# Splitting the gate-row copy in two and moving the gate's sigmoid behind the tick's sigmoids, in a two-layer triangle kernel

## The chip, the cores and the metric

The kernel runs on one core of a Trainium2 chip. The metric is the device time of one launch in microseconds (us); the program uses one core, so the slowest core is that core. The kernel before took 919.1 us, the median of three runs (917.87 to 920.25).

## What is computed

Two layers work on x of shape 1 x 256 x 256 x 64. Each normalises over the last axis, makes two gated products `left` and `right`, contracts them over one of the two long axes for each channel, projects the result and adds a residual. The second layer also normalises the contraction's result and multiplies its projection by a gate that is computed from the normalised input; the change is in that last part.

```python
def _L1_conv_ref(pair_repr, ln1_w, ln1_b, left1, left2, right1, right2, ln2_w, ln2_b, out_w, gate):
    residual = pair_repr
    x = _layernorm(pair_repr, ln1_w, ln1_b)
    left = jax.nn.sigmoid(x @ left1) * (x @ left2)
    right = jax.nn.sigmoid(x @ right1) * (x @ right2)
    p = jnp.einsum('nsre,nkre->nske', left, right)
    p = _layernorm(p, ln2_w, ln2_b)
    g = jax.nn.sigmoid(jnp.einsum('nsrz,zy->nsry', x, gate))
    q = jnp.einsum('nrse,ez->nsrz', p, out_w) * g
    return residual + q
```

## The kernel before

The 256 x 256 plane is cut into four quadrants of 128 x 128, and a quadrant into 16 steps of 8 columns. A step m belongs to one of three kinds (`QUADRANTS`, line 46): z (input of the first layer), x (output of the first, input of the second) and p (output of the second layer, m from 128 to 191, base `P_BASE`). Beside the steps run the projections, in half chunks of 8 columns (h): TensorE projects, ScalarE takes a sigmoid, VectorE multiplies and writes the operand of the contraction. The contraction itself runs in units.

The order of the work is written out in a table of ticks (`schedule`, line 123). Each engine, and the DMA queue of SyncE, runs its own loop over the same ticks and does in tick t whatever is due in it; the lags (`P_LAGS`, line 103) say how many ticks after its own tick T a step reaches each of its parts. The engines wait for one another by semaphores alone, so tick t of one engine is not the same time as tick t of another. A step's part that is due is done in the order in which the loop names it, and an engine that waits holds up all that its program has behind.

The p steps run in four stages of 16 ticks. In the first and the second (`"p with chunks"`, lines 156 to 160) a tick holds a p step and two half chunks of projections; between them lie contractions. In the third (`"p in contraction"`) a tick holds a step and a contraction unit, in the fourth (`"p alone"`) only a step. In a tick t of the first two stages

- SyncE's queue (loop at line 709) loads x for the residual of the step three ticks back (`load_x`, L609), stores the output of the step five ticks back (`store_out`, L676), loads a chunk of the projection's input (`load_chunk`, L628) into the slot that TensorE's projections of this same tick have just set free (the wait on `projected`, line 622), and in every second tick loads gate rows for two steps (`load_gate`, L649);
- TensorE (line 1487) does the gate's product of the step of the tick before (`gate_product`, L1483 and L1484), the two half projections (L1388 and L1389), the output projection (`mix`, L1458) and the turning of a step (`turn`, L1432);
- ScalarE (line 1002) takes the gate's sigmoid of the step three ticks back (`gate_out`, L972), the sigmoids of the two halves that TensorE projected in the tick before (`gates`, L915), evacuates the turned step (`turn_out`, L935) and, in every second tick, copies the loaded gate rows into the order of columns that the product reads (`spread_gate`, L981);
- VectorE multiplies the first half (`make`, L1093), takes the statistics of a p step (L1142), multiplies the second half, then scales, normalises and centres (L1242, L1228, L1220);
- GpSimd adds the residual (`add_residual`, L840) and takes the root of the variance (L806, L808).

The gate rows w serve the steps 2w and 2w+1 of the p steps. For w below 16, the first two stages, they land in one buffer (`gchunk`, line 396), so a load waits until the copy of the rows before is done (line 648); for w from 16 on there are two buffers. The copy goes into one of two buffers `gspread`. The names in the trace are those of the memory that is reused: the loaded rows and the even copies are called `xt`, the odd copies `masks`, the gate's product `ps_x`, the gate `words`.

```python
                pe.wait_ge(gate_spread, after(n // 2))
                pe.wait_ge(gate_sig, after(n - 2))
```

These two lines (1479 and 1480) hold up the gate's product: it needs the copied rows, and the gate's sigmoid of two steps before, whose place in PSUM it takes.

Of the kernel before, what the change touches and what calls it, by code (L numbers as in the profile page):

```python
# [8 lines left out]
ACT = mybir.ActivationFunctionType  # L9
# [13 lines left out]
COLS = 8  # L23
# [16 lines left out]
def after(n):  # L40
    return START + 1 + n
# [45 lines left out]
for _k in range(DIRECT, K_END):  # L87
# [15 lines left out]
P_LAGS = dict(stats=0, root=0, centre=0, norm=1, turn=1, turn_out=2, mix=2, spread=-1,  # L103
              gate=1, gate_out=3, scale=3, load=3, residual=4, store=5, gate_load=-3, project=0, gates=1, make=1)
LATE_Z_LAGS = dict(Z_LAGS, norm=3, low=4, turn_x=5, xt=6, col=6, store=7)
# [239 lines left out]
def triangle_layers(nc, x, mask, ln_w, ln_b, W_ap, b_ap, W_ag, b_ag, W_bp, b_bp, W_bg, b_bg,  # L345
# [11 lines left out]
    with ExitStack() as ctx:  # L357
# [189 lines left out]
        def gchunk_of(w):  # L547
            return gchunk if w < CHUNKS else chunk[:, w % 2]
# [36 lines left out]
        def by_group(columns):  # L585
            return columns.rearrange("p (g j r) -> p j g r", g=GROUPS, r=GRP)

        def by_vector(columns):
            return columns.rearrange("p (j g r) -> p j g r", g=GROUPS, r=GRP)
# [5 lines left out]
        def _(sp):  # L595
# [43 lines left out]
            def load_gate(m):  # L639
# [6 lines left out]
                if w == CHUNKS:  # L646
                    sp.wait_ge(projected, after(2 * K_END - 1))
                sp.wait_ge(gate_spread, after(w - 1 if w < CHUNKS else w - 2))
                sp.dma_start(gchunk_of(w).rearrange("p (g j r) -> p g j r", g=GROUPS, r=GRP),  # L649
# [212 lines left out]
        def _(act):  # L862
# [111 lines left out]
            def spread_gate(m):  # L974
                w = (m - P_BASE) // 2
                act.wait_ge(gchunk_landed[w % 2], 16 * (w // 2 + 1))
                act.wait_ge(gate_mm, after(2 * w - 3))
                if w == 1:

                    act.wait_ge(mixed, after(4 * STEPS - 1))  # L980
                a.activation(by_vector(gspread[w % 2]), by_group(gchunk_of(w)), ACT.Copy).then_inc(gate_spread, 1)  # L981

# [19 lines left out]
            for t in range(T_END):  # L1002
# [5 lines left out]
                for m in due("turn_out", t):  # L1008
                    if m >= LAST_BASE:
                        turn_out(m)  # L1010
                for m in due("gate_out", t):
                    gate_out(m)
                if unit and unit[1] % 2 and unit[0] not in VECTOR_MASKS:
# [3 lines left out]
                for h in due_halves("gates", t):  # L1017
                    gates(h)
                if t == 0:
                    prepare_first()  # L1020
# [287 lines left out]
        def _(pe):  # L1308
# [165 lines left out]
            def gate_product(m):  # L1474
                n, h = m - P_BASE, m % 2
                if n < 2:
                    pe.wait_ge(xt_done, after(P_BASE - 1))
                    pe.wait_ge(added, after(4 * STEPS - 1))
                pe.wait_ge(gate_spread, after(n // 2))
                pe.wait_ge(gate_sig, after(n - 2))  # L1480
# [67 lines left out]
```

## Time and profile before

| what | value |
|---|---|
| time of the runs, median and ends | 919.1 us, 917.87 to 920.25 |
| span of the profiled execution | 919.8 us |
| TensorE matmul busy | 793.0 us, 86% of the span |
| TensorE weight load busy | 760.1 us, 83% |
| VectorE busy | 675.5 us, 73% |
| ScalarE busy | 594.6 us, 65% |
| GpSimd busy | 597.2 us, 65% |
| data moved by DMA | 211.89 MB, mean 230 GB/s |

The span runs from the first to the last instruction of one profiled execution; no separate time of that execution is shown, and the span lies within the three runs. The busy shares are means over stages that differ. The stages that matter here are the first p stage (from about 604 to 670 us), the second (704 to 770), the third (805 to 865) and the fourth (868 to the end).

### The profile page before, as it was taken

To read this page: it belongs to the slowest core of one execution; us is meant where nothing else is said; L and a number is where in the kernel's file an instruction comes from. 1 tells how busy PE (TensorE), PEld (TensorE's weight loads), DVE (VectorE), ACT (ScalarE), POOL (GpSimd) and SP (SyncE) were. 2 spreads that over 40 slices of the span, in tenths; PEclk is the share of its full clock that TensorE was granted. 3 is DMA by queue.
4 is the path that set the end of the run, shared out by engine and by line. 5 is a ranking of instruction groups with operands and counts; after the bars stand their busy time and mean duration, and the time that the engine had idled before them with its cause. 6 is when DMAs were issued, how large, how long until landed. Compare 5 with 4: busy or idle time off the path is not lost.

```text
span 919.8 us, 25161 instructions
## 1 busy us (share of the span) xinstructions
PE 793.0 (86%) x9246; PEld 760.1 (83%) x9246; DVE 675.5 (73%) x1967; ACT 594.6 (65%) x816; POOL 597.2 (65%) x581
## 2 busy tenths in 40 slices
PE   3765667798989999799999998999899999999785
PEld 2654656798988998799988887988899989999775
DVE  5999998984998499845677876068834896067695
ACT  3998897476774477435777665377635775367675
POOL 6989996442885088706996665247742776189786
PEclk9999999999999999999999999999999999999999
DMA  4446665889994399678777797669852995966775
GB/s 129 114 120 201 199 202 177 286 301 379 301 325 134 98 277 319 204 233 310 219 211 236 210 297 285 252 179 281 277 183 84 277 299 160 344 215 218 228 258 192
DMA packets 154448, 211.89 MB, mean 230 GB/s; under 512 B 10712, under 2 KB 92888, under 8 KB 152280
## 3 DMA queue, kind: packets, MB, share of 16 engines
q1 hardware_dynamic: 153764, 210.21, 71.4%
q8 instruction: 75, 1.23, 0.5%
q14 instruction: 45, 0.37, 0.1%
q10 hardware_dynamic: 564, 0.08, 0.1%
HBM read 126.37 MB, written 83.89 MB: 229 GB/s over the span
## 4 chain that ended last, share of the span: by engine, by line
PE 38%; DVE 16%; DMA 14%; issue 13%; POOL 8%; ACT 6%; SPq 4%; DVEq 0%; POOLq 0%; ACTq 0%
PE bank L1409 20%; DVE stats L1142 6%; DMA xin<-in_x_dram 5%; PE ps_w L1458 4%; DMA xin<-x 4%; PE ps_t L1432 3%; PE bank L1388 3%; PE bank L1389 2%; POOL rstd L808 2%; POOL xin L840 2%; DMA xt<-xt 2%; POOL words L827 2%; DMA chunk<-xt 2%; DVE rhs L1093 1%; ACT xt L951 1%
## 5 line engine op out<-in xcount | busy, mean ns | idle before, releaser
L1409 PE MATMUL bank<-rhs,lhs 128*128 128x128 f32 x1536 | 226.9, 281 | 13.2 <-issue 4.8
L1409 PEld LDWEIGHTS bank<-rhs,lhs 128*128 128x128 f32 x1536 | 199.9, 196 | 14.8 <-issue 6.3
L808 POOL TENSOR_TENSOR rstd<-var,minus_half 128x8 f32<-128x8 f32 x112 | 198.6, 1773 | 8.8
L806 POOL TENSOR_TENSOR var<-stats,c_eps 128x8 f32<-128x8 f32 x112 | 29.4, 263 | 186.9 <-DVE stats L1142 186.9
L827 POOL TENSOR_TENSOR words<-xin,stats 128x504 f32<-128x504 f32 x128 | 134.3, 1050 | 10.9 <-PE ps_x L1469 6.2
L834 POOL TENSOR_TENSOR words<-words 128x504 bf16<-128x504 f32 x96 | 105.7, 1101 | 53.9 <-DVE words L1228 53.0
L915 ACT ACTIVATE sig<-bank 128x512 f32<-128x512 f32 x192 | 112.8, 609 | 29.7 <-PE bank L1389 28.4
L1142 DVE BATCH_NORM_STATS2 stats<-xin 128x6 f32<-128x128 f32 x512 | 123.1, 286 | 7.7 <-DMA xin<-in_x_dram 7.5
L951 ACT ACTIVATE xt<-ps_x 128x1024 bf16<-128x1024 bf16 x96 | 98.5, 1026 | 44.1 <-PE ps_x L1469 37.2
L840 POOL TENSOR_TENSOR xin<-xin,words 128x512 f32<-128x512 f32 x64 | 88.6, 1384 | 44.5 <-DMA xin<-x 38.7
L1469 PE MATMUL ps_x<-ident_b,words 128*128 128x128 bf16 x1024 | 80.9, 223 | 33.7 <-POOL words L834 31.3
L1458 PE MATMUL ps_w<-w_out,opair 128*128 128x128 f32 x704 | 97.2, 281 | 10.4 <-ACT opair L935 10.4
L1409 PE MATMUL bank<-rhs,quad 128*128 128x128 f32 x512 | 101.3, 280 | 1.3 <-DVE rhs L1087 1.2
L1469 PEld LDWEIGHTS ps_x<-ident_b,words 128*128 128x128 bf16 x1024 | 66.7, 101 | 41.3 <-POOL words L834 37.1
L1228 DVE TENSOR_TENSOR words<-words,rstd 128x504 f32<-128x504 f32 (+1 forms) x112 | 82.4, 736 | 22.4 <-POOL words L827 21.0
L1458 PEld LDWEIGHTS ps_w<-w_out,opair 128*128 128x128 f32 x704 | 86.6, 193 | 12.9 <-ACT opair L935 12.8
L1142 DVE BATCH_NORM_STATS2 stats<-lhs 128x6 f32<-128x128 f32 x192 | 42.3, 282 | 73.2 <-ACT lhs L1000 73.2
L1093 DVE TENSOR_TENSOR rhs<-bank,sig 128x512 f32<-128x512 f32 x96 | 65.4, 682 | 23.1 <-ACT sig L915 23.1
L1409 PEld LDWEIGHTS bank<-rhs,quad 128*128 128x128 f32 x512 | 78.3, 193 | 1.6 <-DVE rhs L1087 1.4
L1388 PE MATMUL bank<-w_both,chunk 128*128 128x128 bf16 x512 | 70.5, 228 | 8.6 <-DVE rhs L1093 3.6
L1388 PE MATMUL bank<-w_rhs,chunk 128*128 128x128 bf16 x512 | 64.5, 221 | 15.1 <-ACT chunk L962 12.8
L1388 PEld LDWEIGHTS bank<-w_both,chunk 128*128 128x128 bf16 x512 | 65.0, 148 | 12.0 <-issue 12.0
(161 smaller groups left out, 2114.8 us busy)
## 6 DMA issues: line engine op xcount, KB each, us to landing
chunk<-xt SPq DMA_DIRECT2D x80, 512.0 KB, 4.7
xin<-in_x_dram SPq DMA_DIRECT2D x128, 256.0 KB, 3.8
xt<-xt SPq DMA_DIRECT2D x64, 512.0 KB, 5.5
x<-xin SPq DMA_DIRECT2D x64, 256.0 KB, 4.3
xin<-x SPq DMA_DIRECT2D x64, 256.0 KB, 4.9
out_dram<-xin SPq DMA_DIRECT2D x64, 256.0 KB, 4.5
spill<-lhs SPq DMA_DIRECT2D x8, 1024.0 KB, 5.9
chunk<-xcol SPq DMA_DIRECT2D x16, 512.0 KB, 5.6
```

Source lines behind the costliest of these rows:

```text
L808: g.tensor_tensor(rstd[:, m % 2], var[:, m % 2], minus_half[:, :], ALU.pow).then_inc(rooted, 1)
L827: g.tensor_tensor(centred_in(m)[:, :, lo:], src[:, :, lo:], stats[:, m % 4, :, 1:2].broadcast_to([P, COLS, C - lo]), ALU.subtract).then_in ...
L834: g.tensor_tensor(parts[:, n, :, 1:, 0], words[:, n, :, 1:], parts[:, n, :, 1:, 1], ALU.subtract).then_inc(low_p, 1)
L840: g.tensor_tensor(xin[:, m % RING], xin[:, m % RING], gt[:, m % 2], ALU.add).then_inc(summed, 1)
L915: a.activation(sig[:, s], v[:, 0:C, :], ACT.Sigmoid).then_inc(gated, 1)
L951: a.activation(dst.rearrange("p g j r -> p j g r"), ps_x[:, place_of_x(m)].rearrange("p j (g r) -> p j g r", r=GRP), ACT.Copy).then_inc(xt ...
L1142: last = v.bn_stats(stats[:, m % 4, c:c + 2, :].rearrange("p a s -> p (a s)"), src)
L1228: v.tensor_tensor(centred_in(m)[:, :, lo:], centred_in(m)[:, :, lo:], root_of(m).unsqueeze(2).broadcast_to([P, COLS, C - lo]), ALU.mult).t ...
L1388: mm(ps[:, n, :], x_vec, w[:, 0, :], start=True, stop=False)
L1409: last = mm(bank[:, n], operand_of(q // 4, "lhs", kh)[:, c, :], operand["rhs"][:, kh, c, :], start=kh == 0, stop=kh == HALVES - 1)
L1458: last = mm(mixed_in(m)[:, 2 * n:2 * n + 2, :], opair_of(m)[:, n, :], w[:, :], start=layer == 1, stop=True, skip_group_check=layer == 0)
L1469: last = nc.tensor.transpose(ps_x[:, place_of_x(m), n, :], parts[:, m % WORDS, n].rearrange("p c a -> p (c a)"), ident_b[:, :])
```

## The change

The copy of gate rows, one ScalarE instruction for two steps, becomes two instructions of half the columns. The half of the even step stays at the end of its tick; the half of the odd step is done one tick later, behind that tick's sigmoids. In ticks that have sigmoids of halves, the gate's sigmoid moves from ahead of them to behind them. The semaphore `gate_spread` now counts halves. The load of gate rows still waits until the whole copy before it is done, and is due two ticks ahead of its step where it was three (in the first, second and fourth p stage; the third keeps three).

```diff
-              gate=1, gate_out=3, scale=3, load=3, residual=4, store=5, gate_load=-3, project=0, gates=1, make=1)
+              gate=1, gate_out=3, scale=3, load=3, residual=4, store=5, gate_load=-2, project=0, gates=1, make=1)
...
-                sp.wait_ge(gate_spread, after(w - 1 if w < CHUNKS else w - 2))
+                sp.wait_ge(gate_spread, after(2 * (w - 1 if w < CHUNKS else w - 2) + 1))
...
             def spread_gate(m):
-                w = (m - P_BASE) // 2
+                w, h = (m - P_BASE) // 2, m % 2
+                js = slice(COLS * h, COLS * (h + 1))
                 act.wait_ge(gchunk_landed[w % 2], 16 * (w // 2 + 1))
-                act.wait_ge(gate_mm, after(2 * w - 3))
+                act.wait_ge(gate_mm, after(m - P_BASE - 4))
...
-                a.activation(by_vector(gspread[w % 2]), by_group(gchunk_of(w)), ACT.Copy).then_inc(gate_spread, 1)
+                a.activation(by_vector(gspread[w % 2])[:, js], by_group(gchunk_of(w))[:, js], ACT.Copy
+                             ).then_inc(gate_spread, 1)
...
-                for m in due("gate_out", t):
-                    gate_out(m)
+                if not due_halves("gates", t):
+                    for m in due("gate_out", t):
+                        gate_out(m)
...
                 for h in due_halves("gates", t):
                     gates(h)
+                if due_halves("gates", t):
+                    for m in due("gate_out", t):
+                        gate_out(m)
+                for m in due("spread", t):
+                    if m % 2:
+                        spread_gate(m)
...
-                pe.wait_ge(gate_spread, after(n // 2))
+                pe.wait_ge(gate_spread, after(n))
```

On SyncE's queue, at the head of the first p stage (L649 are loads of gate rows, L628 loads of chunks, L609 loads of x, L676 stores of the output), the order before:

```order
L649 DMA xt<-xt 128x8x256 x2
L628 DMA chunk<-xt 128x2048 x2
L649 DMA xt<-xt 128x8x256
L628 DMA chunk<-xt 128x2048
L609 DMA xin<-x 128x512
L628 DMA chunk<-xt 128x2048
L649 DMA xt<-xt 128x8x256
L609 DMA xin<-x 128x512
```

and with the change:

```order
L649 DMA xt<-xt 128x8x256
L628 DMA chunk<-xt 128x2048
L649 DMA xt<-xt 128x8x256
L628 DMA chunk<-xt 128x2048 x2
L649 DMA xt<-xt 128x8x256
L609 DMA xin<-x 128x512
L628 DMA chunk<-xt 128x2048
L609 DMA xin<-x 128x512
L628 DMA chunk<-xt 128x2048
L649 DMA xt<-xt 128x8x256
```

Each load of gate rows from w = 1 on stands behind one chunk load more than before: w = 1 behind the first of the stage and w = 2 behind the third, where they stood ahead of the first and behind the second.

On ScalarE, two ticks from the middle of the first p stage (L915 are the sigmoids of halves, L972 the gate's sigmoid, L935 the evacuation of a turned step, L981 or L982 the copy of gate rows), the order before:

```order
L981 ACTIVATE xt<-xt 128x2048
L972 ACTIVATE words<-ps_x 128x512
L915 ACTIVATE sig<-bank 128x512 x2
L935 ACTIVATE opair<-ps_t,ln 128x512
L972 ACTIVATE words<-ps_x 128x512
L915 ACTIVATE sig<-bank 128x512 x2
L935 ACTIVATE opair<-ps_t,ln 128x512
L981 ACTIVATE masks<-xt 128x2048
```

and with the change:

```order
L982 ACTIVATE xt<-xt 128x1024
L915 ACTIVATE sig<-bank 128x512 x2
L972 ACTIVATE words<-ps_x 128x512
L982 ACTIVATE xt<-xt 128x1024
L935 ACTIVATE opair<-ps_t,ln 128x512
L915 ACTIVATE sig<-bank 128x512 x2
L972 ACTIVATE words<-ps_x 128x512
L935 ACTIVATE opair<-ps_t,ln 128x512
L982 ACTIVATE masks<-xt 128x1024
```

The even half is still the last instruction of its tick; the gate's sigmoid and the odd half now follow the two sigmoids of the next tick.

## Rows read from the trace of the kernel before

**Rows 1.** Windows of two ticks each, first p stage: length, busy time by engine, clock, DMA share, GB/s
```profile
620.06:628.49 8.43, 8.12 (x122) 7.90 (x122) 8.22 (x19) 6.09 (x9) 6.08 (x7) 1.00 0.87 264
628.49:638.51 10.02, 8.24 (x122) 7.83 (x122) 7.68 (x19) 6.82 (x10) 7.91 (x7) 1.00 1.01 324
```
**Rows 2.** Timeline of ScalarE in the first p stage: start us, length us, instruction, [idle before]
```profile
633.93 0.60 ACT L972 ACTIVATE words<-ps_x 128x512 f32<-128x512 f32 x1 [1.05 <-POOL xin L840]
634.43 1.08 ACT L915 ACTIVATE sig<-bank 128x512 f32<-128x512 f32 x2
...
640.58 1.90 ACT L981 ACTIVATE masks<-xt 128x2048 bf16<-128x2048 bf16 x1
...
649.62 1.91 ACT L981 ACTIVATE xt<-xt 128x2048 bf16<-128x2048 bf16 x1 [0.49 <-DMA xt<-xt]
```
**Rows 3.** Waits in the first p stage, 604 to 671 us: total us, times, longest
```profile
ACT words L972 <- POOL xin L840: 8.0, 8, 1.5
```
**Rows 4.** Timeline of SyncE's queue in the first p stage: start us, issue us, DMA
```profile
604.46 0.33 SPq L628 DMA_DIRECT2D chunk<-xt  x1
...
611.52 0.32 SPq L628 DMA_DIRECT2D chunk<-xt  x1
...
638.51 0.32 SPq L628 DMA_DIRECT2D chunk<-xt  x1
...
642.37 0.32 SPq L628 DMA_DIRECT2D chunk<-xt  x1
642.74 0.53 SPq L649 DMA_DIRECT2D xt<-xt  x1
...
665.39 0.32 SPq L628 DMA_DIRECT2D chunk<-xt  x1
```
**Rows 5.** What SyncE's queue waited for, 605 to 670 us: total us, times, longest
```profile
SPq L628 <- PE bank L1389: 35.5, 15, 3.8
```
**Rows 6.** Line 649, seven loads each, 601 to 660 us, then 701 to 760 us
```profile
DMA to landing us min/median/max: 4.3/5.9/6.8
...
DMA to landing us min/median/max: 4.1/5.8/7.2
```
**Rows 7.** ScalarE's copies of half the size elsewhere (line 951): min/median/max ns
```profile
L951 ACT ACTIVATE xt<-ps_x x96: 1011/1024/1155, 56.3 to 582.4; 128x1024 bf16<-128x1024 bf16 x96
```
**Rows 8.** Timeline of VectorE, then of TensorE, behind the sigmoid of 634.43 us
```profile
635.05 0.69 DVE L1093 TENSOR_TENSOR rhs<-bank,sig 128x512 f32<-128x512 f32 x1 [2.34 <-ACT sig L915]
...
634.67 0.19 PE L1483 MATMUL ps_x<-w_gate,masks 128*128 128x64 bf16 x1 [0.98 <-ACT words L972]
635.11 0.19 PE L1484 MATMUL ps_x<-w_gate,masks 128*128 128x64 bf16 x1
...
637.29 0.25 PE L1388 MATMUL bank<-w_both,chunk 128*128 128x128 bf16 x1 [0.21 <-DVE rhs L1093]
```
**Rows 9.** Timeline of SyncE's queue, then of ScalarE, in the second p stage
```profile
711.50 0.32 SPq L628 DMA_DIRECT2D chunk<-xt  x1
...
747.33 0.32 SPq L628 DMA_DIRECT2D chunk<-xt  x1
...
751.67 1.09 ACT L915 ACTIVATE sig<-bank 128x512 f32<-128x512 f32 x2
...
760.35 1.08 ACT L915 ACTIVATE sig<-bank 128x512 f32<-128x512 f32 x2
```
**Rows 10.** Windows of the third and the fourth p stage, columns as in rows 1
```profile
805.00:860.00 55.00, 54.73 (x644) 54.52 (x645) 39.40 (x99) 37.29 (x43) 49.27 (x44) 0.97 0.68 221
876.00:905.00 29.00, 23.23 (x306) 20.82 (x304) 27.96 (x118) 23.01 (x27) 24.26 (x22) 1.00 0.75 248
```
**Rows 11.** Fourth p stage: SyncE's queue, ScalarE, then line 649's four loads, 870 to 900 us
```profile
879.68 0.34 SPq L676 DMA_DIRECT2D out_dram<-xin  x1
...
886.58 1.91 ACT L981 ACTIVATE xt<-chunk 128x2048 bf16<-128x2048 bf16 x1
...
DMA to landing us min/median/max: 4.5/4.7/5.2
```

## The prediction

> **What bounds the kernel now.** I read the windows first, two ticks at a time. In the first p stage two ticks take 8.43 us where nothing disturbs them, and TensorE is busy for 8.12 of them; the pair from 628.49 us takes 10.02 us with the same work, and it is one of two such among the six pairs between the chunk loads at 611.52 and 665.39 us [rows 1, 4]. So TensorE sets the pace, and something else adds 1.6 us now and then. The timeline of ScalarE names it: the gate's sigmoid stands idle for 1.05 us until GpSimd has added a residual, the two sigmoids of the halves stand behind it, and VectorE's multiplication, which frees TensorE's banks, waits 2.34 us for them [rows 2, 8]. The waits by line put this at 8.0 us in eight times over the stage [rows 3]. The copy of gate rows takes 1.90 us in one tick of two, and the next one waited 0.49 us for its load, issued at 642.74 us and used at 649.62 us: a lead of 6.9 us [rows 2, 4].
>
> Then I ask when that load is issued. SyncE's queue spends most of its time on the chunk load, which waits for TensorE's projection of the same tick (35.5 us in 15 times) [rows 5]; the load of gate rows follows it by 0.37 us [rows 4]. So this load's time is set by TensorE's tick, not by the copy that frees its buffer.
>
> **The change part by part.**
>
> *The load of gate rows.* With the single buffer it now waits for the odd half of the rows before, and so it is due one tick later: by the order on SyncE's queue it stands behind one more chunk load. The even half is still at the end of its old tick. The lead of 6.9 us shrinks by one tick, half of 8.43, or 4.2 us, to 2.7 us. The loads land in 4.1 to 7.2 us, with medians of 5.9 and 5.8 us [rows 6]. The even half must therefore wait for its load, on ScalarE, with the next tick's sigmoids behind it. What was a loose pipeline becomes a closed ring of two ticks: load, even half, sigmoids, multiplications, projections, chunk load, next load. I add up its length.
>
> - Even half: half of 1.90 is 0.95 us, if nothing is fixed in it; the copies of 1,024 columns from PSUM take 1.02 us [rows 2, 7]. I take 0.95. By the Trainium skill ("ScalarE: Activation LUTs", Rules for kernel authors), an instruction costs about 0.3 us and 0.83 ns an element, an estimate of 1.15 us for a half; the ring would be 0.2 us longer and the sum some 3 us higher. The rows of 1,024 columns lie below that.
> - From the first sigmoid to the chunk load: today 634.43 to 638.51, 4.08 us, in a tick that was held up in just this place [rows 2, 4]. In it VectorE's first multiplication starts 0.62 us after the sigmoid, and the chunk load comes 1.22 us after the second half's projection starts at 637.29 [rows 8]. With the change the gate's sigmoid comes behind both sigmoids. TensorE's gate product, ahead of the projections in its tick, waits for it: two sigmoids at 0.48 us each (1.08 less 0.60), the gate's sigmoid 0.60, then 0.14 to the product (634.67 less the end at 634.53), and 0.5 for the product itself (634.67 to 635.11, and the last matmul's step) [rows 2, 8]. The first half's projection starts 2.2 us after the first sigmoid, the second half's 1.0 us later (an estimate: the 1.22 less the DMA's dispatch), the chunk load 1.22 us after that. This makes 4.4 us.
> - From the chunk load to the gate load: 0.4 us.
> - Landing: between 4.1 and 7.2 us. I take 5.6, a little below the medians, since longer ticks leave a queue in which less is still under way, while the chunk load ahead and the loads of x behind stay.
>
> Together 0.95 + 4.4 + 0.4 + 5.6 = 11.35 us for two ticks, well above 8.43, so the ring sets the pace, not TensorE.
>
> *First p stage.* The first such load (w = 1) goes behind the chunk load of 604.46: 604.46 + 0.4 + 5.6 + 0.95 = 611.4 for the sigmoid, and 4.1 more (no gate's sigmoid is due yet) for the chunk load, 615.5 in place of 611.52: +4.0. Then six turns of the ring, w = 2 to 7, take 68.1 us where 611.52 to 665.39 took 53.9: +14.2. Sum +18.2.
>
> *Second p stage.* The same start, +4.0 at 711.50. Four turns take 45.4 us where 711.50 to 747.33 took 35.8: +9.6, so that this chunk load comes at 760.9. Its gate load (w = 14) gives 760.9 + 0.4 + 5.6 + 0.95 = 767.9 for the sigmoid that was at 751.67 [rows 9]. For w = 15 no chunk load stands ahead any more, and the load goes as soon as the odd half is done: 0.96 + 0.60 + 0.95, or 2.5 us later, at 770.4; with 4.9 us to land (between 4.1 and 5.6, nothing ahead) and the half, the sigmoid comes at 776.2, before at 760.35: +15.8.
>
> *The gate's sigmoid behind the sigmoids.* It takes the wait for GpSimd's residual out of the sigmoids' way; what that was worth is already in the spans I replaced, as they hold the 10.02 us pairs. With the ring in force the loads of x, issued ahead of the stalled tick, have landed when GpSimd wants them, so I count neither a further gain nor a wait. Its cost is the 0.3 us by which 4.4 exceeds 4.08.
>
> *Sixteen extra instructions in the first two stages, sixteen in the later two.* In the third stage the load's lead is unchanged, and TensorE is busy for 54.73 of 55.00 us; in the fourth VectorE is for 27.96 of 29.00 [rows 10]. ScalarE is busy for 37.29 and 23.01 us of these, so it has 18 and 6 us free, which covers them; without that cover they would cost their fixed part, 0.1 us each, 1.6 us. The loads of the fourth stage move behind the next output store, for w = 28 that of 879.68, to about 880.0; the copy at 886.58 leaves 6.5 us, and they land in 4.5 to 5.2 [rows 11]. Zero, with 1.3 us of slack; were that gone, about as much for each of four loads.
>
> Sum: 18.2 + 15.8 = 34.0 us. The profiled execution has a span of 919.8 us, no time of its own beside it, and stands 0.7 us above the median of 919.1. So 953.8 against the span and **953 us** against the median.
>
> **The rivals.**
>
> 1. *The load lands faster.* In stretched ticks it may find the queue empty and land as the fastest did, 4.1 us. That takes 1.5 us from each of 14 loads, 21 us: 932 us. For it: both minima of the row, 4.1 and 4.3 us [rows 6]. Against: the chunk load is 0.4 us ahead and the load of x right behind in every turn, and the medians hold just such loads.
> 2. *No change, or nearly.* The ring costs what the pairs cost today if a load lands in 5.6 - 34/14 = 3.2 us: 919 us. Nothing among 14 rows is that short. By the Trainium skill ("DMA: Bandwidth & Descriptors", Anatomy of one DMA) a DMA takes about 2.0 us and its bytes at 436 GB/s, which for 512 KB is an estimate of 3.2 us, and the time would be just this. The trace disagrees, 4.1 us at least.
> 3. *Faster.* If the gate load were not behind the chunk load's wait and landed in time, then only the two gains would count: the gate's sigmoid no longer holds the halves, and the copy is spread evenly. All pairs would come to 8.43: 53.87 less six of them is 3.3 us, 35.83 less four is 2.1 [rows 4, 9], together 5.4 us, some 914 us. It speaks for it that the waits of rows 2 and 3 are real and that the change takes them off the sigmoids. It decides from a lead of about 5.6 us, the landing, against my 2.7.
> 4. *Slower still.* The gate's product now stands behind a sigmoid that can wait for GpSimd's add and so for a load of x; if the wait of up to 1.5 us [rows 3] came in each of 13 turns, 972 us.
>
> **How the numbers follow.** Forecast 0.70, rival 1 0.14, rival 2 0.03, rival 3 0.06, rival 4 0.07. Within the forecast the landing may be 4.5 to 6.5 us, which over 14 loads is -15 and +13 us: 938 to 966. The range for 8 in 10 takes in rival 1 and leaves out rivals 2 to 4 (0.16): 931 to 967. About 0.3% (2.8 us) is what a measurement of this kernel can tell from no change. Faster by more: 0.06; within: 0.03; slower by more: 0.91.
>
> **What would show it.** Right: in both stages the pairs of ticks take 10.5 to 12 us and TensorE idles about 3 us in each; ScalarE's even halves show idle time for the load of gate rows, 3 us or so each, 14 times; the gate loads follow the first, third, fifth chunk load by 0.4 us; the third and fourth p stage keep their lengths. Wrong: even halves without that idle time, which is rival 3 if pairs are at 8.43, or pairs that are long with ScalarE waiting for GpSimd's add, rival 4. A half copy far from 0.95 us or a landing far from 5.6 would change the size and not the mechanism.

## The result and the profile after

| what | before | after |
|---|---|---|
| time of the runs, median and ends | 919.67 us, 917.87 to 920.29 | 968.04 us, 963.11 to 973.35 |
| ratio to before, with its 95% interval | | 1.0534, 1.0504 to 1.0565 |
| span of the profiled execution | 919.8 us | 967.7 us (its own time 969.58) |
| mean granted clock of TensorE | 0.985 | 0.967 |
| TensorE matmul busy | 793.0 us | 805.5 us |

The kernel is 48 us slower, where 34 had been forecast; 968 lies 1 us above the range. All ratios here and below leave out single slow runs, such as one of 4301.75 us of the kernel before beside experiments 9 and 10, which its median of 918.13 there still counts. Between the two profiled executions the difference of 47.9 us is spread as follows.

| stretch | before | after | difference | forecast |
|---|---|---|---|---|
| first p stage, first to fifteenth chunk load | 604.46 to 665.39: 60.93 | 604.09 to 687.23: 83.14 | +22.2 | +18.2 |
| second p stage, first chunk load to the sigmoid of its last pair | 704.49 to 760.35: 55.86 | 726.64 to 803.45: 76.81 | +20.95 | +15.8 |
| third p stage, first to last quadrant copy | 809.02 to 860.76: 51.74 | 849.58 to 909.22: 59.64 | +7.9 | 0 |
| everything else | 751.3 | 748.1 | -3.2 | 0 |

Two of the 3.2 us given back lie at the head of the third stage: between its first copy of gate rows and its first quadrant copy 3.65 us pass, before 5.71.

**The pairs of ticks.** The windows of the kernel after, with the columns of [rows 1]; the first three answer to [rows 1], the last to [rows 10]:

```profile
616.35:627.35 11.00, 7.96 (x122) 7.65 (x122) 6.70 (x16) 6.60 (x10) 5.17 (x6) 1.00 0.61 192
627.35:639.91 12.56, 9.25 (x121) 8.95 (x121) 8.81 (x23) 6.61 (x10) 7.67 (x7) 0.87 0.66 210
738.17:749.17 11.00, 8.40 (x122) 8.18 (x123) 6.86 (x16) 6.60 (x10) 5.17 (x6) 0.96 0.66 194
...
855.00:903.00 48.00, 42.47 (x496) 41.17 (x492) 33.22 (x79) 28.28 (x38) 38.46 (x34) 1.00 0.56 178
```

A pair has the same 121 or 122 matmuls as before and takes 11.0 to 11.3 us, or 12.4 to 13.2; in the first of these rows TensorE stands idle for 3.0 us. Of the ten such pairs in the two stages the four short ones have a clock of 0.96 or more, the six long ones of 0.92 or less. The DMA engines are busy for 0.61 to 0.72 of a pair, in the two pairs of [rows 1] for 0.87 and 1.01: they are not what is short. The last row is a part of the third stage; from 812 to 860 us, in the kernel before, TensorE was busy throughout.

**The ring.** ScalarE's timeline of the kernel after, two turns of the ring, answers to [rows 2]; the third fence is SyncE's queue, which answers to [rows 4]; the second gives all copies of gate rows (line, xcount: shortest, median, longest ns), and what ScalarE waited for ahead of them:

```profile
622.01 1.06 ACT L982 ACTIVATE xt<-xt 128x1024 bf16<-128x1024 bf16 x1 [3.49 <-DMA xt<-xt]
622.97 1.07 ACT L915 ACTIVATE sig<-bank 128x512 f32<-128x512 f32 x2
...
633.27 1.06 ACT L982 ACTIVATE masks<-xt 128x1024 bf16<-128x1024 bf16 x1 [3.76 <-DMA xt<-xt]
634.24 1.07 ACT L915 ACTIVATE sig<-bank 128x512 f32<-128x512 f32 x2
```

```profile
L982 ACT ACTIVATE xt<-xt x16: 1048/1056/1069, 599.0 to 796.0; 128x1024 bf16<-128x1024 bf16 x16
...
  DMA xt<-xt: 51.3, 13
```

```profile
616.35 0.32 SPq L628 DMA_DIRECT2D chunk<-xt  x1
616.72 0.53 SPq L649 DMA_DIRECT2D xt<-xt  x1
...
627.35 0.32 SPq L628 DMA_DIRECT2D chunk<-xt  x1
627.72 0.53 SPq L649 DMA_DIRECT2D xt<-xt  x1
...
639.91 0.32 SPq L628 DMA_DIRECT2D chunk<-xt  x1
640.29 0.53 SPq L649 DMA_DIRECT2D xt<-xt  x1
```

Follow one turn: chunk load at 616.35, gate load 0.37 us later, even half at 622.01 after 3.49 us of waiting for that load, sigmoids 0.96 us later, next chunk load 4.38 us after the first sigmoid, at 627.35. That is 11.0 us, and each step waits for the one before it. The next turn has 0.37, 5.55, 0.97 and then 5.67 in place of 4.38. Thirteen even halves waited 51.3 us in all for gate rows. The times from issue to landing, of seven loads each as in [rows 6], first from 600 to 680 us, then from 725 to 800:

```profile
DMA to landing us min/median/max: 5.3/5.5/5.9
...
DMA to landing us min/median/max: 4.2/5.8/6.1
```

Behind the wait stand the same engines as in [rows 8]: VectorE's multiplication, and TensorE's gate product, which now waits for the gate's sigmoid (L972) behind the two sigmoids of the halves. First VectorE's timeline of the kernel after, then TensorE's:

```profile
634.85 0.69 DVE L1102 TENSOR_TENSOR rhs<-bank,sig 128x512 f32<-128x512 f32 x1 [3.62 <-ACT sig L915]
```

```profile
624.67 0.19 PE L1492 MATMUL ps_x<-w_gate,masks 128*128 128x64 bf16 x1 [3.04 <-ACT words L972]
...
635.93 0.19 PE L1492 MATMUL ps_x<-w_gate,xt 128*128 128x64 bf16 x1 [3.31 <-ACT words L972]
```

**The clock.** Windows of 1 us behind these two idle times, columns as above (PE, PEld, DVE, ACT, POOL, clock, DMA share, GB/s):

```profile
625.00:626.00 1.00, 1.00 (x25) 1.00 (x21) 1.00 (x3) 1.00 (x2) 0.71 (x2) 1.00 0.02 6
626.00:627.00 1.00, 1.00 (x20) 1.00 (x18) 1.00 (x3) 0.74 (x2) 1.00 (x1) 1.00 0.00 0
...
636.00:637.00 1.00, 1.00 (x23) 1.00 (x23) 1.00 (x4) 1.00 (x2) 0.45 (x2) 0.82 0.29 113
637.00:638.00 1.00, 1.00 (x13) 1.00 (x11) 1.00 (x2) 0.42 (x1) 1.00 (x1) 0.50 0.06 25
638.00:639.00 1.00, 1.00 (x12) 1.00 (x11) 0.87 (x3) 0.60 (x1) 1.00 (x2) 0.50 0.01 2
```

After the idle time of 3.04 us the clock stays at its upper level; after that of 3.31 us it goes to 0.50, the level of 1.2 GHz, and the projections follow each other by 107 ns, in the turn before by 62. It comes just between the sigmoids and the chunk load, a step of the ring that takes 5.67 us in place of 4.38.

The length of the idle time alone does not decide. Later in the same kernel the clock falls after 2.90 us, and in experiment 9, the last two rows, it stays up after 3.36; in both cases TensorE had been busy without a gap for over 5 us before:

```profile
770.41 0.21 PE L1492 MATMUL ps_x<-w_gate,masks 128*128 128x64 bf16 x1 [2.90 <-ACT words L972]
771.00:772.00 1.00, 1.00 (x16) 1.00 (x14) 1.00 (x3) 0.88 (x2) 0.92 (x2) 0.50 0.34 123
...
766.67 0.19 PE L1494 MATMUL ps_x<-w_gate,masks 128*128 128x64 bf16 x1 [3.36 <-ACT words L972]
767.00:768.00 1.00, 1.00 (x25) 1.00 (x22) 1.00 (x3) 1.00 (x2) 0.71 (x2) 1.00 0.21 76
```

**The third stage.** Waits of SyncE's queue, then of all engines, from 849 to 911 us (total us, times, longest), and then the timelines of SyncE, GpSimd and ScalarE there, all of the kernel after:

```profile
SPq L649 <- ACT masks L982: 18.0, 3, 6.9
SPq L649 <- ACT xt L982: 10.5, 2, 5.5
```

```profile
ACT words L972 <- POOL xin L840: 21.1, 12, 2.9
...
POOL xin L840 <- DMA xin<-x: 8.7, 4, 2.8
```

```profile
862.79 0.53 SPq L649 DMA_DIRECT2D chunk<-xt  x1
863.42 0.60 SPq L609 DMA_DIRECT2D xin<-x  x1
...
872.45 0.53 SPq L649 DMA_DIRECT2D chunk<-xt  x1
873.09 0.59 SPq L609 DMA_DIRECT2D xin<-x  x1
```

```profile
869.51 1.27 POOL L840 TENSOR_TENSOR xin<-xin,words 128x512 f32<-128x512 f32 x1 [2.84 <-DMA xin<-x]
```

```profile
870.88 0.60 ACT L972 ACTIVATE words<-ps_x 128x512 f32<-128x512 f32 x1 [2.87 <-POOL xin L840]
871.37 1.05 ACT L982 ACTIVATE masks<-chunk 128x1024 bf16<-128x1024 bf16 x1
```

In the kernel before the first three of these waits are 13.5, 7.6 and 13.7 us, that for the loads of x 1.5. Read the fences as a chain: the gate load of 872.45 goes out when the odd half that began at 871.37 is done; that half stands behind the gate's sigmoid of 870.88, which waited 2.87 us for GpSimd's add; the add waited 2.84 us for a load of x; and the loads of x stand on SyncE's queue right behind the gate loads. This is a second ring, through SyncE's queue, and it is new: the whole copy stood at the end of the tick ahead, before that sigmoid.

### The profile page after: what moved, and what is told of

Read it like the earlier page. It is cut to its first block, busy times and chain, and to the rows that moved or that the text cites. A ratio compares the mean times of both kernels' runs of the same rounds, so it can differ in the third digit from the quotient of the medians.

```text
span 967.7 us, 25225 instructions
## 1 busy us (share of the span) xinstructions
PE 805.5 (83%) x9246; PEld 772.1 (80%) x9246; DVE 672.8 (70%) x1967; ACT 598.1 (62%) x848; POOL 589.4 (61%) x581
## 4 chain that ended last, share of the span: by engine, by line
PE 33%; DMA 18%; DVE 14%; issue 13%; POOL 9%; ACT 8%; SPq 3%; POOLq 0%; DVEq 0%; ACTq 0%
PE bank L1418 14%; DMA xt<-xt 8%; DMA xin<-in_x_dram 5%; DVE stats L1151 5%; PE bank L1397 5%; PE bank L1398 4%; DMA xin<-x 3%; POOL rstd L808 3%; POOL words L827 3%; PE ps_w L1467 2%; PE ps_t L1441 2%; ACT sig L915 2%; POOL words L834 1%; ACT xt L951 1%; POOL xin L840 1%
## 5 line engine op out<-in xcount | busy, mean ns | idle before, releaser
L808 POOL TENSOR_TENSOR rstd<-var,minus_half 128x8 f32<-128x8 f32 x112 | 193.0, 1723 | 8.8
L806 POOL TENSOR_TENSOR var<-stats,c_eps 128x8 f32<-128x8 f32 x112 | 26.6, 237 | 213.3 <-DVE stats L1151 213.1
L827 POOL TENSOR_TENSOR words<-xin,stats 128x504 f32<-128x504 f32 x128 | 136.4, 1066 | 12.4 <-PE ps_x L1478 7.4
L915 ACT ACTIVATE sig<-bank 128x512 f32<-128x512 f32 x192 | 112.9, 607 | 42.9 <-PE bank L1398 41.9
L1467 PE MATMUL ps_w<-w_out,opair 128*128 128x128 f32 x704 | 100.6, 287 | 14.0 <-ACT opair L935 14.0
L1467 PEld LDWEIGHTS ps_w<-w_out,opair 128*128 128x128 f32 x704 | 89.4, 199 | 17.7 <-ACT opair L935 17.2
L1102 DVE TENSOR_TENSOR rhs<-bank,sig 128x512 f32<-128x512 f32 x96 | 65.6, 683 | 46.6 <-ACT sig L915 46.4
L1397 PE MATMUL bank<-w_both,chunk 128*128 128x128 bf16 x512 | 78.0, 246 | 9.8 <-DVE rhs L1102 4.9
L1397 PEld LDWEIGHTS bank<-w_both,chunk 128*128 128x128 bf16 x512 | 68.9, 152 | 10.9 <-issue 10.9
```

Of the source, the lines that this page charges most:

```text
L808: g.tensor_tensor(rstd[:, m % 2], var[:, m % 2], minus_half[:, :], ALU.pow).then_inc(rooted, 1)
L827: g.tensor_tensor(centred_in(m)[:, :, lo:], src[:, :, lo:], stats[:, m % 4, :, 1:2].broadcast_to([P, COLS, C - lo]), ALU.subtract).then_in ...
L915: a.activation(sig[:, s], v[:, 0:C, :], ACT.Sigmoid).then_inc(gated, 1)
L1397: mm(ps[:, n, :], x_vec, w[:, 0, :], start=True, stop=False)
L1467: last = mm(mixed_in(m)[:, 2 * n:2 * n + 2, :], opair_of(m)[:, n, :], w[:, :], start=layer == 1, stop=True, skip_group_check=layer == 0)
```

## The experiments

The theory is the ring: the time comes from a load of gate rows that is issued one tick late, held by TensorE's tick, plus the clock that falls in the idle time and the second ring of the third stage. The rivals: the halves themselves or the moved sigmoid cost it, or the load is slow to land wherever it is issued.

**1. The late load alone.** The kernel before, with the whole copy and the gate's sigmoid in its old place:

```diff
-              gate=1, gate_out=3, scale=3, load=3, residual=4, store=5, gate_load=-3, project=0, gates=1, make=1)
+              gate=1, gate_out=3, scale=3, load=3, residual=4, store=5, gate_load=-2, project=0, gates=1, make=1)
```

> The kernel before with one edit: gate_load=-2 in the lags of the p steps, nothing split or moved. If the late load closes the ring, as I argue, the first two p stages lose nearly all that they lose in the changed kernel: ring of 1.8 (whole copy) + 4.1 (sigmoid to chunk load) + 0.4 + 5.5 (landing) = 11.8 us a pair of ticks against 8.4 to 10.0, some 955 to 962 us in all, with the third p stage as long as before (about 52 us from its first to its last quadrant copy). Rival: the split or the moved sigmoid costs the time; then this kernel stays within 10 us of 919.

Measured 975.72 us against 920.25 of before, a ratio of 1.0578 (1.0514 to 1.0643). One tick in one number makes the whole loss, without halves and without a moved sigmoid. The upper end of what was expected was passed by some 14 us. Windows of two of its pairs:

```profile
623.07:636.46 13.39, 9.46 (x122) 9.15 (x122) 7.85 (x20) 6.51 (x9) 6.60 (x7) 0.87 0.61 197
636.46:649.54 13.08, 9.28 (x121) 8.96 (x121) 7.50 (x19) 6.51 (x9) 6.26 (x7) 0.88 0.61 202
```

The pairs are longer than in the change, and most have the lower clock. From the first to the sixteenth chunk load of the first stage it takes 94.66 us, the change 87.37, before 64.81; from the first to the twelfth of the second 70.21, 64.69 and 46.72. So in these stages, by one profiled execution of each, half copies with the moved sigmoid give back some 13 us of what the late load costs; the third stage, with whole copies, keeps 51.77 us.

**2. A second buffer for the gate rows.** The change, with every second load of gate rows put into two blocks of `staged` that are free in these stages; the load then waits for the copy two before and is due three ticks ahead again:

```diff
-            return gchunk if w < CHUNKS else chunk[:, w % 2]
+            if w < CHUNKS:
+                return staged[:, 0:2].rearrange("p n k -> p (n k)") if w % 2 else gchunk
+            return chunk[:, w % 2]
...
-                sp.wait_ge(gate_spread, after(2 * (w - 1 if w < CHUNKS else w - 2) + 1))
+                sp.wait_ge(gate_spread, after(2 * (w - 2) + 1))
```

(and `gate_load=-3`.)

> The changed kernel with a second landing buffer for gate rows in the first two p stages (memory that is idle by then), the load waiting for the rows two before, and due three ticks ahead again; split and moved sigmoid stay. If the ring is the cause, pairs of ticks fall to 8.4 to 8.7 us in the first two stages; the third p stage keeps its new length of about 60 us, as its load still waits for an odd half. Together 917 to 924 us. Rival: the split and the moved sigmoid themselves cost; then it stays above 935 us.

Measured 920.64 us, 1.0004 (0.9967 to 1.0042). The loss is gone with everything else of the change in place. The load still takes its time, a median of 6.1 us in the first stage; it is not late any more. A window of one pair:

```profile
612.78:620.98 8.20, 7.96 (x122) 7.66 (x122) 7.69 (x18) 6.97 (x11) 4.85 (x4) 1.00 0.89 265
```

The third stage, at 58.60 us from its first to its last quadrant copy, is not mended by it.

**3. The gate load of the third stage a tick later.** The change, with

```diff
-    "p in contraction": dict(P_LAGS, gate_out=2, spread=0, gate_load=-3),
+    "p in contraction": dict(P_LAGS, gate_out=2, spread=0, gate_load=-2),
```

> The changed kernel with gate_load=-2 in the third p stage too. There the load is due in the tick whose odd half it has to wait for, and SyncE's queue stands still with the loads of x behind it. If that queueing is why the third stage went from 51.7 to 59.6 us, the stage is back at 52 to 54 and the total is 5 to 8 us below the changed kernel. Rival: the split copies themselves lengthen the stage; then nothing changes. Third possibility: a load one tick later arrives late there as well, and the stage grows.

Measured 964.44 us, 1.0472 (1.0412 to 1.0533). The stretch from the first to the last quadrant copy is at 51.49 us, as before: the loads of gate rows now hold up SyncE's queue there for 10.6 us (851 to 905 us), where they held it up for 28.5. But the median fell by 3.6 us only; by the ratios it is some 6, and the two intervals overlap. ScalarE's timeline shows where some of it went, at the head of the stage:

```profile
846.57 1.06 ACT L982 ACTIVATE xt<-chunk 128x1024 bf16<-128x1024 bf16 x1 [3.38 <-DMA chunk<-xt]
```

The stage's first gate loads come late now, and 67.1 us pass from the last chunk load but one of the second stage to the first quadrant copy, in the change 62.2 (787.41 to 849.58).

**4. TensorE kept at work in the idle time.** The change, with the turn's transposes repeated four times in the ticks of the fourteen stalls; the repeated ones write the same values to the same place:

```diff
-                for n in range(COLS // 2):
-                    last = nc.tensor.transpose(ps_t[:, n, :], src[:, n], ident[:, :])
+                o2 = m - P_BASE
+                again = 4 if 0 <= o2 < 2 * STEPS and o2 % 2 == 0 and o2 % STEPS != STEPS - 2 else 0
+                for _ in range(1 + again):
+                    for n in range(COLS // 2):
+                        last = nc.tensor.transpose(ps_t[:, n, :], src[:, n], ident[:, :])
```

> The changed kernel in which TensorE, ahead of the 14 stalls, does the turning of that step five times in place of once, with the same data to the same place: about 2 us of work in some 3 us of idle time. If the pairs of 12.4 to 12.7 us are long because TensorE comes out of the stall at the lower of its clocks, all pairs fall to 11.0 to 11.3 us and the total by 8 to 12 us. Rival: the long pairs are long by their data paths (odd or even buffer, landing); then they stay and the total is the same or a few us longer.

Measured 961.61 us, 1.0437 (1.037 to 1.0504): with more work 6.4 us faster by the medians, which is less than expected, and some 9 by the ratios. Windows of three pairs:

```profile
633.58:644.57 10.99, 9.70 (x138) 9.40 (x138) 7.65 (x19) 6.60 (x10) 6.42 (x7) 1.00 0.71 240
644.57:655.93 11.36, 9.69 (x138) 9.39 (x138) 7.65 (x19) 6.60 (x10) 6.42 (x7) 1.00 0.71 233
742.58:755.13 12.55, 10.73 (x137) 10.43 (x137) 8.69 (x23) 6.59 (x10) 7.46 (x7) 0.89 0.64 211
```

Neighbouring pairs now both have the full clock and take 11.0 and 11.4 us; in others it still falls. In the profiled execution the two stages, from first to last chunk load, are only 3.1 us shorter in all: three pairs keep a clock of 0.88 or 0.89, and one of them waits for a load that took 7.4 us to land.

**5 and 6. Two buffers, with whole copies in the later stages, and its twin without the moved sigmoid.** The first is experiment 2 and, in the third and fourth p stage, both halves at the end of the even tick:

```diff
-                    if m % 2:
+                    if m % 2 and m < P_BASE + 2 * STEPS:
                         spread_gate(m)
...
+                        if m >= P_BASE + 2 * STEPS:
+                            spread_gate(m + 1)
```

The twin has `gate_out` back ahead of the sigmoids of the halves in every tick:

```diff
-                if not due_halves("gates", t):
-                    for m in due("gate_out", t):
-                        gate_out(m)
+                for m in due("gate_out", t):
+                    gate_out(m)
...
-                if due_halves("gates", t):
-                    for m in due("gate_out", t):
-                        gate_out(m)
```

> The kernel with two landing buffers, in which the third and fourth p stages copy both halves in the even tick, as before the change (two instructions, back to back). If the third stage was long because its load of gate rows waits for an odd half one tick later, with the loads of x behind it on SyncE's queue, the stage is back at 52 to 53 us and the total is 913 to 916 us, 5 to 7 us below the kernel with two buffers and some 4 us below the kernel before. Rival: the third stage's length came from the extra instructions; then nothing is gained on 920 us.

> The kernel with two landing buffers and whole copies in the later stages, and the gate's sigmoid ahead of the halves' sigmoids as before the change: the split copy alone. If the moved sigmoid is what takes the residual's wait off the halves, this one keeps some pairs of 10 us and is 1 to 4 us slower than its twin with the moved sigmoid. Rival: the split alone gives it all; then both are equal.

Measured 912.98 us, 0.9943 (0.9921 to 0.9965), and 919.41 us, 1.0009 (0.9981 to 1.0037), both against 919.07. The third stage is back at 51.99 us, 6.6 less than in experiment 2: it is the odd half behind the gate's sigmoid that had cost it. The twin is 6.4 us slower, more than expected; with the sigmoid ahead again, halves gain nothing that can be told from the kernel before.

**7. The moved sigmoid alone**, in the kernel before:

```diff
-                for m in due("gate_out", t):
-                    gate_out(m)
+                if not due_halves("gates", t):
+                    for m in due("gate_out", t):
+                        gate_out(m)
...
+                if due_halves("gates", t):
+                    for m in due("gate_out", t):
+                        gate_out(m)
```

> The kernel before with one edit: in ticks with sigmoids of halves the gate's sigmoid comes behind them. The waits for GpSimd's add no longer hold the halves, worth at most 5 us by the pairs of 10.0; but behind a whole copy of 1.9 us the gate's product then waits for the gate's sigmoid. I expect 915 to 920 us, same or slightly faster. Rival: the gate's product at the head of TensorE's tick stalls in every second tick; then 922 to 928.

Measured 914.67 us, 0.9952 (0.9928 to 0.9975). This piece of the change gains by itself and needs nothing of the rest; what halves and a second buffer add to it in experiment 5, 1.7 us, lies within the intervals.

**8. The gate load ahead of the chunk load.** The change, with its one buffer and its late load; only the order of the two loads within a tick of SyncE's queue is turned round:

```diff
-                for n in LOADS_AT.get(t, []):
-                    load_chunk(n)
                 for m in due("gate_load", t):
...
                         load_gate(m)
+                for n in LOADS_AT.get(t, []):
+                    load_chunk(n)
```

> The changed kernel with one edit on SyncE's queue: in a tick the load of gate rows stands ahead of the chunk load instead of behind it; the buffer stays single and the load due two ticks ahead. If the chunk load's wait for TensorE is what makes the ring long, the load now goes as soon as the odd half is done, about 2.5 us after the first sigmoid in place of 4.8, and the ring is 0.95 + 2.5 + 5.5 = 9.0 us a pair: the first two stages lose under 8 us in place of 42, the third stage stays long, total 922 to 932 us. Rival: the buffer, not the queue, sets the time; then it stays above 950.

Measured 925.52 us, 1.0074 (1.0041 to 1.0107). Of 48 us, 6 are left, most of them the third stage (59.22 us). Its windows, SyncE's queue and the landings of 600 to 660 us:

```profile
615.85:623.70 7.85, 7.85 (x122) 7.67 (x122) 7.53 (x19) 6.72 (x10) 6.05 (x6) 1.00 0.83 230
623.70:631.54 7.84, 7.84 (x122) 7.65 (x122) 7.84 (x18) 5.17 (x8) 6.97 (x7) 1.00 1.02 331
```

```profile
617.91 0.53 SPq L649 DMA_DIRECT2D xt<-xt  x1
619.78 0.32 SPq L628 DMA_DIRECT2D chunk<-xt  x1
```

```profile
DMA to landing us min/median/max: 4.0/4.2/7.2
```

The load leaves when the odd half is done, 1.87 us ahead of the chunk load and not 0.4 behind it, and lands in 4.2 us where it took 5.5. Both shorten the ring: TensorE is never idle in these two pairs. It does not hold for all; over the two stages ten halves still wait for gate rows, 21.5 us in all, where it was thirteen and 51.3.

**9 and 10. The two terms beside the ring, taken off in turn.** The change with whole copies in the later stages (the edit of experiment 5), and the same with the turn's transposes repeated, here six times:

```diff
+                again = 6 if 0 <= o2 < 2 * STEPS and o2 % 2 == 0 and o2 % STEPS != STEPS - 2 else 0
```

> The changed kernel in which the third and fourth p stages copy both halves in the even tick; the first two stages as in the change. The term that my sum set to zero, alone: the third stage back at 52 to 53 us from 59.6, total 5 to 8 us below the changed kernel, 960 to 964 us. Rival: the earlier run with two buffers gained its 7.7 us elsewhere; then the total stays at 967 to 969.

> As the kernel with whole copies in the later stages, and with TensorE kept at work in the 14 stalls by doing the turning seven times in place of once. With both terms that my sum lacked taken out, the total should come to what the sum gave, 950 to 956 us, with pairs of ticks of 10.9 to 11.4 us. Rival: the clock is not what lengthens the long pairs; then it stays at the time of its twin, 960 to 964.

Measured 960.98 us, 1.0493 (1.0415 to 1.0571), and 959.32 us, 1.045 (1.0374 to 1.0525), both against 918.13. Whole copies put the third stage at 52.40 us, 7.2 less than in the change. The median falls by the same 7 us; by the ratios it is some 4, and the intervals overlap, so the stage shows this and the total does not contradict it. A window of the first of the two, in that stage, shows TensorE without a gap, as the kernel before has it:

```profile
860.00:890.00 30.00, 30.00 (x361) 29.90 (x360) 21.70 (x57) 22.04 (x30) 26.84 (x26) 1.00 0.69 225
```

The repeated turns gave 1.7 us, within the scatter of the runs (951.34 to 962.36), and missed the expectation by 3. What the clock costs is seen in the one step of the ring in which it falls, from the first sigmoid behind the even half to the next chunk load. Over the ten turns of each profile (six in the first stage, four in the second):

| profile | turns with the clock at 1.00 in this step: number, step | turns with a lower clock: number, step, mean clock |
|---|---|---|
| the change | 4, 4.37 to 4.40 us | 6, 5.15 to 5.79 us, 0.69 to 0.80 |
| experiment 3 | 3, 4.38 | 7, 5.21 to 5.78, 0.69 to 0.79 |
| experiment 4 | 7, 4.37 to 4.38 | 3, 5.41 to 5.64, 0.70 to 0.76 |
| experiment 9 | 3, 4.38 to 4.39 | 7, 5.18 to 6.16, 0.57 to 0.80 |
| experiment 10 | 8, 4.36 to 4.40 | 2, 5.54 to 5.81, 0.71 to 0.78 |

No turn falls between the two groups, and where TensorE is kept at work the number of low turns drops from 6 to 3 and from 7 to 2. The ten steps together shrink by 3.3 us (50.6 to 47.3) and by 6.5 (52.9 to 46.4). The rest of the ten turns grows at the same time, by 1.4 us (69.5 to 70.9) and 3.8 (68.9 to 72.7), which is why the total shows so little.

**11. What the parts are worth together.** Experiment 5, with the gate load ahead of the chunk load as in experiment 8; its edits are those of experiments 2, 5 and 8 together:

```diff
+                return staged[:, 0:2].rearrange("p n k -> p (n k)") if w % 2 else gchunk
...
+                for n in LOADS_AT.get(t, []):
+                    load_chunk(n)
...
+                    if m % 2 and m < P_BASE + 2 * STEPS:
```

> The kernel with the split, the moved sigmoid, two landing buffers and whole copies in the later stages, and in a tick the load of gate rows ahead of the chunk load. In the run with the load ahead of the chunk load the gate rows landed in 4.0 to 4.8 us and undisturbed pairs of ticks took 7.85 us, TensorE busy throughout. If the load's place is still what makes pairs of over 9 us, as the loads of x land late behind it, the total falls by another 2 to 5 us, 908 to 911. Rival: the DMA engines, at a share of 0.95 to 1.0 in these pairs, are the bound; then it stays at 911 to 915.

Measured 907.55 us against 917.81, 0.9899 (0.9867 to 0.9932): faster than both kernels. No even half of these two stages waits for its load any more, and a pair can be as short as TensorE's work:

```profile
615.72:623.55 7.83, 7.83 (x122) 7.64 (x122) 7.83 (x18) 6.60 (x10) 6.34 (x6) 1.00 0.88 261
```

## Why the prediction came out as it did

**Right: the ring and its steps.** Even half 0.95 forecast, 0.96 from start to start; first sigmoid to chunk load 4.4, measured 4.38 at the full clock; chunk load to gate load 0.4, measured 0.37; landing 5.6, medians 5.5 and 5.8. The whole turn was put at 11.35 us, and where the clock held it took 11.0 to 11.3. By the Trainium skill ("ScalarE: Activation LUTs", Rules for kernel authors) the half was estimated at 1.15 us, a budget for an instruction with its bias as a pointer operand, while these copies are given none; the profile has 1.056 for one alone, but the next instruction starts 0.96 us after it, and the ring sees only that.

**Wrong: the step from the first sigmoid to the chunk load, 4.4 us.** It was summed from rows with the clock at 1.00, and the forecast itself let TensorE idle for 3 us in each turn, without asking what the clock does then. The ten turns took 70.88 and 49.24 us, 120.1 in all, against 113.5 forecast. In the four turns with the clock at 1.00 in this step it took 4.37 to 4.40 us; in the six others, where the clock fell to 0.50, 5.15 to 5.79. The ten steps come to 50.6 us against 44: that is the whole +6.6. The other terms of the turn came out as forecast, by the sum if not one by one: chunk load to even half took 59.9 us in ten turns against 60.0. Six of the ten pairs, at 12.4 to 13.2 us, so lie outside the 10.5 to 12 that the prediction named as a sign of being right. The first turns of the stages (12.26 and 11.53 us, clock 0.86 and 0.89) add 1.7, again with a lower clock in this step (5.05 and 4.76 us, where 4.1 had been forecast), and the end of the second 0.8. That is 9.1 us missed in these two stages. The table under experiments 9 and 10 shows the step to go with the clock in all fifty turns; how much of the total would come back at the full clock is not shown, as the rest of the turn grew where the clock was held up.

**Wrong: "In the third stage the load's lead is unchanged".** The step looked for ScalarE's free time to cover two halves, which it does, and at the number of the table, which stays at -3. It did not ask when the buffer comes free. There the load waits for the odd half of the rows two loads before, which the change puts a tick later and behind a sigmoid that waits for GpSimd; SyncE's queue stands still with the loads of x behind it, and GpSimd's add waits for those. It costs 7.9 us inside the stage, and the rest of the kernel gives 3.2 back: +4.7. Experiment 3, by a later load, and experiments 5 and 9, by whole copies, take 8.2, 6.6 and 7.2 us out of the stage. With the 9.1 us this is the whole miss in the profiled executions: 34.0 + 9.1 + 4.7 = 47.8 of the 47.9 us.

**The rivals.** *The load lands faster* (932): no; only the second stage had one at 4.2 us. What it supposed is real in another order of the queue, though: in experiment 8 the median is 4.2. *No change* (919): it wanted 3.2 us. By the Trainium skill ("DMA: Bandwidth & Descriptors", Anatomy of one DMA — SWDGE (gpsimd) path) 3.2 us is the estimate for 512 KB, from a fit to DMAs issued by GpSimd, while SyncE issues these. In the thirteen profiles of this case no load of gate rows landed in less than 3.8, and the median of the change was 5.5 in the first stage. *Faster* (914): its condition, a load that is not behind the chunk load's wait, is what experiment 5 grants by a second buffer, and the 912.98 us there agree with it, with whole copies in the later stages; without them, in experiment 2, it is 920.64. *Slower still* (972): nearest in time, but not in its place. In the first and second p stage the gate's sigmoid never waited for GpSimd's add; the gate's product waited for that sigmoid as part of the ring (19.2 and 16.6 us in six and five times). The wait that it described came in the third stage.

The prediction also held that loads of x would have landed when GpSimd wants them. GpSimd waited 21.6 us for them in the first stage and 19.6 in the second. Of what waited for GpSimd in these stretches the trace shows one store, for 0.9 us, so it does not enter the sum.

**What stays open.** How much of the 48 us the clock makes as a total: the steps in which it fell are 6.6 us over the forecast in ten turns, while two runs with repeated turns are 6.4 and 1.7 us faster by the medians. In each of these two one load took 7.1 to 7.4 us to land, and whether the added work has a part in that was not tried. What makes the clock fall after 2.90 us and stay after 3.36 is not shown. Why the sigmoid's place is worth 6.4 us with halves (experiments 5 and 6) and 4.4 with whole copies (experiment 7) is not settled either; the one is 0.66% by the ratios and the other 0.48%, and the intervals overlap.

## What to carry to other kernels

When a copy is moved later, ask first which buffer it frees, and then which load waits for that buffer on which queue, and what stands behind it there: a tick of 4 us on ScalarE cost 48 us by a load that missed its place ahead of another wait, in the first two stages, and by the loads queued behind it, in the third. A lead that is shorter than the landing closes a ring, and its turn could here be summed from rows to within 3% where the clock held; but if TensorE idles in the sum, the step behind the idle time has two lengths, here 4.4 us and 5.2 to 5.8, and the range has to take in both. And take a change apart: of this one, a moved sigmoid alone is worth 4.4 us, and with a second buffer, an earlier load and whole copies in the later stages it gains 10.

## What the runs showed of the hardware

- TensorE's granted clock fell to 0.50 after an idle time of 3.31 us and not after one of 3.04 in the turn before, with the same work in both; but it also fell after one of 2.90 us and, in experiment 9, stayed up after one of 3.36. The projections then follow each other by 107 ns and not by 62, and the step that holds them takes 5.15 to 5.79 us in place of 4.4.
- A load of 512 KB of gate rows landed in 5.5 us right behind a chunk load and in 4.2 (medians of the first p stage) when it was issued 1.9 us ahead of one, experiment 8. It is not the place alone: in experiment 11 it is ahead too, but right behind a load of x and a store, and takes 6.0.
- With TensorE busy throughout, a pair of ticks takes 7.83 to 7.85 us (experiments 8 and 11). The 8.43 us that the prediction read as undisturbed still held 0.3 us in which TensorE was idle.
- Two half copies are busy for 2 x 1.056 = 2.11 us where the whole takes 1.91. The next instruction on ScalarE starts 0.1 us before the end that the profile gives. From start to start the halves so take 0.96 us each, 1.92 together, against 1.80 to 1.82 for the whole in the kernel before: the split is all but free.
